# Attention outputs made transposed, with the probabilities scaled before they are turned

### What is the reference?

```python
scores = jnp.einsum('bhqd,bhkd->bhqk', Q, K) / math.sqrt(DH)
attn = jax.nn.softmax(scores + mask[None, None], axis=-1)
out = jnp.einsum('bhqk,bhkd->bhqd', attn, V)
out = out.transpose(0, 2, 1, 3).reshape(b, l, H * DH)
out = _lora_proj(out, wo, oA, oB, lora_scale)
```

### What was edited?

The probabilities are multiplied by the reciprocal row sums (new step D, on ScalarE in the loop and on VectorE in the last step) before their transposition T. The product O then takes V as the stationary operand, 64 of the 128 dimensions at a time, and the transposed probabilities as the moving one, so that its result has dimensions on partitions and queries on columns. The scaling of outputs and the transposition X on TensorE, with their buffer, are gone; ScalarE's X reads O's result. The lists of the engines are put in another order, and in the last step a small square root (R) comes ahead of T 2 on ScalarE.

```diff
@@ -27,20 +27,19 @@
 
 
 
-PE_STEP = [("S", 0), ("Q", 0), ("Q", 1), ("V", 0), ("Q", 2), ("T", 0), ("T", 1), ("G", 0),
-           ("Q", 3), ("O", 0), ("O", 1), ("S", 1), ("V", 1), ("P", 0), ("Q", 4), ("X", 0),
-           ("X", 1), ("G", 1), ("Q", 5), ("T", 2), ("W", 0), ("W", 1), ("V", 2), ("T", 3),
-           ("Q", 6), ("O", 2), ("O", 3), ("V", 3), ("X", 2), ("X", 3), ("G", 2), ("Q", 7),
-           ("W", 2), ("W", 3)]
-
-ACT_STEP = [("A", 0), ("E", 0), ("E", 1), ("V", 0), ("T", 0), ("T", 1), ("GH", 0), ("O", 0), ("O", 1),
-            ("V", 1), ("E", 2), ("X", 0), ("X", 1), ("E", 3), ("PH", 0), ("GH", 1), ("T", 2),
-            ("V", 2), ("T", 3), ("O", 2), ("O", 3), ("V", 3), ("X", 2), ("X", 3), ("GH", 2),
+PE_STEP = [("S", 0), ("Q", 0), ("Q", 1), ("V", 0), ("Q", 2), ("G", 0), ("Q", 3), ("T", 0),
+           ("T", 1), ("S", 1), ("V", 1), ("O", 0), ("O", 1), ("P", 0), ("Q", 4), ("G", 1), ("Q", 5),
+           ("W", 0), ("W", 1), ("T", 2), ("T", 3), ("V", 2), ("Q", 6), ("O", 2), ("O", 3),
+           ("V", 3), ("G", 2), ("Q", 7), ("W", 2), ("W", 3)]
+
+ACT_STEP = [("A", 0), ("E", 0), ("E", 1), ("V", 0), ("D", 0), ("D", 1), ("GH", 0), ("T", 0), ("T", 1),
+            ("V", 1), ("E", 2), ("X", 0), ("X", 1), ("E", 3), ("PH", 0), ("D", 2), ("D", 3),
+            ("GH", 1), ("T", 2), ("T", 3), ("V", 2), ("X", 2), ("X", 3), ("V", 3), ("GH", 2),
             ("GR", 0)]
 
-DVE_STEP = [("M", 0), ("M", 1), ("QA", 0), ("QA", 1), ("QA", 2), ("G", 0), ("N", 0), ("N", 1),
-            ("QA", 3), ("M", 2), ("M", 3), ("P", 0), ("QA", 4), ("XL", 0), ("XL", 1), ("G", 1),
-            ("QA", 5), ("W", 0), ("N", 2), ("W", 1), ("N", 3), ("QA", 6), ("XL", 2), ("XL", 3),
+DVE_STEP = [("M", 0), ("M", 1), ("QA", 0), ("N", 0), ("QA", 1), ("N", 1), ("QA", 2), ("G", 0),
+            ("QA", 3), ("M", 2), ("M", 3), ("P", 0), ("XL", 0), ("XL", 1), ("QA", 4), ("N", 2),
+            ("G", 1), ("QA", 5), ("N", 3), ("W", 0), ("W", 1), ("QA", 6), ("XL", 2), ("XL", 3),
             ("G", 2), ("QA", 7), ("W", 2), ("W", 3)]
 
 POOL_STEP = [("A", 0), ("QB", 1), ("GL", 0), ("QB", 3), ("PG", 0), ("PL", 0), ("GL", 1), ("QB", 5),
@@ -49,29 +48,28 @@
...
+            (1, "R", 0), (1, "T", 2), (1, "T", 3), (1, "X", 2), (1, "ZR", 0), (1, "X", 3),
+            (1, "U", 0), (1, "ZK", 0), (1, "ZK", 1), (1, "U", 1)]
+            (0, "W", 1), (0, "QA", 6), (0, "QA", 7), (0, "XL", 2), (0, "XL", 3), (1, "M", 0),
+            (1, "M", 1), (0, "W", 2), (1, "N", 0), (1, "D", 0), (0, "W", 3), (1, "N", 1),
+            (1, "D", 1), (1, "M", 2), (1, "M", 3), (1, "XL", 0), (1, "XL", 1), (1, "N", 2),
+            (1, "D", 2), (1, "W", 0), (1, "N", 3), (1, "D", 3), (1, "W", 1), (1, "ZV", 0),
...
@@ -578,7 +575,7 @@
             act.sem_inc(lora_hi, 1)
             for kept in fill_kept:
                 act.sem_inc(kept, 1)
-            act.sem_inc(o_kept, 2)
+            act.sem_inc(p_scaled, 2)
 
             def split_lora_hi(n, used):
 
@@ -712,25 +709,30 @@
                                                   bias=neg_max[:, n % 2, b:b + 1],
                                                   accum_out=row_sum[:, n % 2, b:b + 1])
                         last.then_inc(exped, 1)
+                    if kind == "D":
+                        act.wait_ge(exped, unit + 1)
+                        act.wait_ge(summed, unit + 1)
+                        for b in range(4):
+                            last = act.activation(probs[:, n % 2, b * 128:b * 128 + 128],
+                                                  probs[:, n % 2, b * 128:b * 128 + 128],
+                                                  ACT.Identity, scale=row_inv[:, n % 2, b:b + 1])
+                        last.then_inc(p_scaled, 1)
                     if kind == "T":
                         act.wait_ge(p_turned, unit + 3)
                         act.activation(probs_t[:, n % 2], UNIT_BANK[n][:, :], ACT.Copy) \
                             .then_inc(p_kept, 1)
-                    if kind == "O":
+                    if kind == "X":
                         act.wait_ge(o_ready, unit + 1)
-                        act.wait_ge(summed, unit + 1)
-                        result = UNIT_BANK[n]
-                        for b in range(4):
-                            last = act.activation(o_norm[:, n % 2, b * 128:b * 128 + 128],
-                                                  result[:, b * 128:b * 128 + 128], ACT.Identity,
-                                                  scale=row_inv[:, n % 2, b:b + 1])
-                        last.then_inc(o_kept, 1)
-                    if kind == "X":
-                        act.wait_ge(o_turned, unit + 1)
+                        if n % 2 == 0:
+
+                            act.wait_ge(w_ready, unit + 1)
                         act.activation(o_hi[:, n % 2], UNIT_BANK[n][:, :], ACT.Copy) \
                             .then_inc(oh_kept, 1)
                     if kind == "U":
                         hi_of_up(n, 16)
+                    if kind == "R":
+
+                        act.activation(small[:, 84:85], id_sb[:, 0:1], ACT.Sqrt)
                     if kind == "ZR":
                         root_after(n)
                     if kind == "ZK":
@@ -1001,7 +1003,7 @@
                                           axis=AX.X, op=ALU.max, negate=True).then_inc(maxed, 1)
                     if kind == "N":
                         dve.wait_ge(exped, unit + 1)
-                        dve.wait_ge(o_kept, unit + 1)
+                        dve.wait_ge(p_scaled, unit + 1)
                         dve.reciprocal(row_inv[:, n % 2], row_sum[:, n % 2]).then_inc(summed, 1)
                     if kind == "XL":
                         dve.wait_ge(oh_kept, unit + 1)
@@ -1024,14 +1026,13 @@
                         variance_after(n)
                     if kind == "ZN":
                         normalise_after(n)
-                    if kind == "OS":
-                        dve.wait_ge(o_ready, unit + 1)
+                    if kind == "D":
                         dve.wait_ge(summed, unit + 1)
+                        view = probs[:, n % 2].rearrange("p (b k) -> p b k", b=4)
                         dve.tensor_tensor(
-                            out=o_norm[:, n % 2].rearrange("p (b d) -> p b d", b=4),
-                            in0=UNIT_BANK[n][:, :].rearrange("p (b d) -> p b d", b=4),
+                            out=view, in0=view,
                             in1=row_inv[:, n % 2].rearrange("p (b o) -> p b o", o=1)
-                            .broadcast_to([128, 4, 128]), op=ALU.mult).then_inc(o_kept, 1)
+                            .broadcast_to([128, 4, 128]), op=ALU.mult).then_inc(p_scaled, 1)
                     if kind == "ZI":
                         dve.wait_ge(z_turned, 2)
                         if n == 0:
@@ -1326,18 +1327,17 @@
                                         if (b, ab, c) == (3, 1, 1):
                                             last.then_inc(scored, 1)
                     if kind == "T":
-                        pe.wait_ge(exped, unit + 1)
+                        if n == 0 and at:
+                            pe.wait_ge(rotated, p * 8 + 12)
+                            pe.wait_ge(w_added, p * 4 + 1)
+                        pe.wait_ge(p_scaled, unit + 3)
                         for b in range(4):
                             last = pe.transpose(UNIT_BANK[n][:, b * 128:b * 128 + 128],
                                                 probs[:, n % 2, b * 128:b * 128 + 128], id_sb[:, :])
                         last.then_inc(p_turned, 1)
                     if kind == "O":
-                        if n == 0:
-                            if at:
-                                pe.wait_ge(rotated, p * 8 + 12)
-                                pe.wait_ge(w_added, p * 4 + 1)
-                            if at:
-                                pe.wait_ge(v_moved[slot], half * 32 + 32)
+                        if n == 0 and at:
+                            pe.wait_ge(v_moved[slot], half * 32 + 32)
                         if not at and n % 2 == 0:
                             pe.wait_ge(v_late[group], 32)
                         pe.wait_ge(p_kept, unit + 1)
@@ -1345,22 +1345,14 @@
                         for b in range(4):
                             for c, source in enumerate((v_off, v_sb)):
                                 q0 = b * 128 + 64 * c
-                                last = pe.matmul(
-                                    result[64 * c:64 * c + 64, b * 128:b * 128 + 128],
-                                    probs_t[:, n % 2, q0:q0 + 64],
-                                    source[:, slot, group * 4 + b, head * 128:head * 128 + 128],
-                                    start=True, stop=True)
+
+                                for d in (0, 64):
+                                    last = pe.matmul(
+                                        result[d:d + 64, q0:q0 + 64],
+                                        source[:, slot, group * 4 + b,
```

(21 more changed lines are left out.)

### Where does the old version spend its time?

How to read it: one execution, slowest core, us unless ns; L and a number is a source line. 1 busy time by engine, 2 the same in 40 slices (tenths; PEclk the granted TensorE clock), 3 DMA queues, 4 the chain that set the end, 5 groups by cost and what they waited for, 6 DMA issues and landing times.

```text
span 450.4 us, 10269 instructions
## 1 busy us (share of the span) xinstructions
PE 434.4 (96%) x3895; PEld 382.8 (85%) x3895; DVE 291.9 (65%) x521; ACT 228.9 (51%) x643; POOL 206.2 (46%) x165
## 2 busy tenths in 40 slices
PE   7999988999999999999999999997999999999996
PEld 6887777889889889889888988886888888888885
DVE  3979555667567578478477475766965456666654
ACT  3452745455566456647456556556563343443421
POOL 0069997555456356365374452521332424334400
PEclk9799999999999999999999999999969999999999
DMA  8911520340330330330240031006020544342112
GB/s 239 355 59 36 119 100 2 89 131 0 89 128 0 87 128 0 81 135 0 41 155 20 10 79 42 1 3 189 22 71 15 130 118 129 81 125 85 48 47 93
DMA packets 15195, 36.95 MB, mean 82 GB/s; under 512 B 2368, under 2 KB 6912, under 8 KB 14720
## 3 DMA queue, kind: packets, MB, share of 16 engines
q1 hardware_dynamic: 15024, 36.59, 28.2%
q10 hardware_dynamic: 144, 0.00, 0.0%
HBM read 27.63 MB, written 1.08 MB: 64 GB/s over the span
## 4 chain that ended last, share of the span: by engine, by line
PE 83%; DVE 6%; DMA 4%; POOL 3%; ACT 1%; issue 1%; SPq 1%; DVEq 0%; POOLq 0%
PE bank L1160 54%; PE bank L1419 8%; PE bank L1320 6%; PE bank L1348 6%; PE bank L1331 3%; PE bank L1360 2%; DMA w_raw<-in_w_qkv 1%; DMA w_raw<-in_w_up 1%; DMA x_sb<-in_x 1%; PE bank L1447 1%; POOL w_lo L282 1%; PE bank L1178 1%; DVE res L879 1%; PE bank L1169 1%; DVE o_lo L1008 1%
## 5 line engine op out<-in xcount | busy, mean ns | idle before, releaser
L1160 PE MATMUL bank<-hi_t,w_hi 128*128 128x512 f32 x240 | 98.2, 409 | 2.2 <-DVE rot_b L871 1.0
L1160 PE MATMUL bank<-lo_t,w_hi 128*128 128x512 f32 x240 | 95.3, 397 | 0.0
L1160 PE MATMUL bank<-hi_t,w_lo 128*128 128x512 f32 x240 | 94.6, 394 | 0.0
L282 POOL TENSOR_TENSOR w_lo<-w_raw,w_hi 128x512 fp32r<-128x512 f32 x23 | 30.1, 1311 | 78.6 <-ACT w_hi L609 52.6
L710 ACT ACTIVATE probs<-probs,neg_max 128x128 f32<-128x128 f32 x128 | 49.7, 396 | 28.8 <-DVE neg_max L999 28.8
L1160 PEld LDWEIGHTS bank<-hi_t,w_hi 128*128 128x128 f32 x240 | 46.0, 192 | 11.5 <-DVE rot_b L871 1.4
L1160 PEld LDWEIGHTS bank<-hi_t,w_lo 128*128 128x128 f32 x240 | 45.8, 191 | 10.3
L1160 PEld LDWEIGHTS bank<-lo_t,w_hi 128*128 128x128 f32 x240 | 46.1, 192 | 6.7
L529 POOL TENSOR_TENSOR w_lo<-w_raw,w_hi 128x512 fp32r<-128x512 f32 x14 | 18.6, 1328 | 63.6 <-ACT w_hi L690 63.6
L1160 PE MATMUL bank<-wo_hi,o_hi 128*128 128x256 f32 x128 | 37.6, 294 | 3.2 <-DVE o_lo L1008 3.1
L996 DVE TENSOR_TENSOR probs<-bank,mask_sb 128x512 f32<-128x512 f32 x32 | 22.0, 686 | 27.1 <-PE bank L1320 27.1
(11 more groups left out here) (145 smaller groups left out, 1145.8 us busy)
## 6 DMA issues: line engine op xcount, KB each, us to landing
w_raw<-in_w_qkv SPq DMA_DIRECT2D x8, 768.0 KB, 4.9
v_off<-v_sb SPq DMA_DIRECT2D x7, 512.0 KB, 5.9
w_raw<-in_w_up SPq DMA_DIRECT2D x14, 256.0 KB, 4.3
lora_raw<-in_lora_pairs SPq DMA_DIRECT2D x9, 384.0 KB, 3.5
v_off<-v_sb SPq DMA_DIRECT2D x7, 448.0 KB, 4.0
x_sb<-gates SPq DMA_DIRECT2D x10, 256.0 KB, 3.9
wo_raw<-in_w_o SPq DMA_DIRECT2D x8, 256.0 KB, 5.0
wo_raw<-in_w_down SPq DMA_DIRECT2D x14, 128.0 KB, 4.1
```

The source lines that it names most:

```text
L282: eng.tensor_tensor(out=w_lo[:, slot, :, cols], in0=w_raw[:, slot, :, cols], in1=w_hi[:, slot, :, cols].bitcast(f32), op=ALU.subtract) \
L1160: last = pe.matmul(dst, lhs(a, at), rhs(b, at), start=n == 1, stop=n == 3 * len(contraction), **more)
```

### How long did it take before?

| | |
|---|---|
| median of 3 runs | 452.26 us (451.81 to 453.74) |
| profiled execution | 452.24 us, span 450.4 us |
| TensorE busy (PE) | 434.4 us, 96% |
| its weight loads (PEld) | 382.8 us, 85% |
| VectorE (DVE) / ScalarE (ACT) / GpSimd (POOL) | 291.9 / 228.9 / 206.2 us |
| PE busy from 80 to 290 us, the loop's steady part | 210.0 of 210 us |
| PE busy from 290 to 330 us, the tail's end | 36.25 of 40 us |
| granted TensorE clock | 0.985 in the mean |

### What was expected?

TensorE was taken to bound the kernel: 452.3 - 14 (output transposition) + 3 (cut product) + 1 (scaling waits) + 1 (last-step waiting) - 1 (earlier square root) = 442 us, 435 to 451 in 8 cases of 10.

### Faster or slower?

Change in run time: +0.71%.

The changed kernel takes 455.36 us (median of 16 runs, 450.99 to 456.82) against 451.80 us for the kernel before (median of 16 runs): a ratio of 1.0071, 95% interval 1.0048 to 1.0094. The profiled execution of the changed kernel has a span of 455.0 us, that of the kernel before 450.4; at 456.82 us it was the slowest of its 16, so the two profiles lie somewhat further apart than the medians.

A forecast was written before the change was run, and what follows sets the result against it.

The forecast's parts named there:

- the price of cutting up the product: Product with V on TensorE: x64 matmuls side by side take 1.9 us per two units, as before; 3 us in all allowed.
- the forecast's first premise: TensorE is busy without a gap from 80 to 290 us, so work it no longer does comes off the end.
- The strongest way to the other side: Product with V: halves load weights one after the other, 3.7 us instead of 1.9, total 467 us; slower by over 0.5%: 0.17.
- The transposition of the outputs: On TensorE, eight transpositions cost 0.87 us per two units; removing them saves 16 x 0.87 = 14 us.
- the scaling of the probabilities: ScalarE, ahead of T: projections fill TensorE's time, so almost no wait; 0.1 us a step, 1 us in all.

### Why was the prediction wrong: the code of TensorE's loop was not in the sum?

The forecast was 442 us, from 452.3 us before; the changed kernel took 455.4, where the kernel before took 451.8 beside it.

**Main cause.** The change cuts the product of probabilities and V into twice as many matmuls, so that TensorE's loop, whose body is two steps (a pair of heads each), grows from about 1,500 to about 1,700 matmuls and weight loads a round. At each of the two returns to the loop's head TensorE then stood still, for 3.32 and 4.38 us, waiting for nothing that the profile shows, and after the second it ran the next scores at half clock, 3.59 us instead of 1.91. With that loop alone written out in line, so that it never returns, the changed kernel took 442.9 us, 1.65% less than the kernel before where the change as made took 0.71% more: the returns cost 2.4%, about 11 us, of which the trace shows 3.3 + 4.4 us in the stops and 1.7 in the slow scores. Two more kernels bind the stops to the amount of code. The kernel before with its product cut up, and nothing else of the change, got two stops of 3.38 us and took 460.2 us, against 450.6. The changed kernel with the product in half as many, whole-array matmuls had none, though it took 470.5 us, since 32 such matmuls took 3.52 us where the 64 small ones had taken 2.02. That the engine waits for its instructions in these stops is inferred from the instruction queue: between 120 and 260 us, while the loop runs, the kernel before moved no packet and the changed one 17, one of them inside each stop. The profile shows no wait for code by name. Code that runs straight on did not stop: the written-out loop moved 32 packets in all, and TensorE stood for none of them at these places.

**The step that failed** is the price of cutting up the product, "If the two halves of the array load and multiply side by side, 64 take 32 x 58 ns = 1.9 us and nothing is lost", with 3 us allowed in all. As a statement on the array it held: 64 matmuls took 2.02 us per two units (a unit is 512 queries of one head) against 1.90 for the 32 before, 16 x 0.12 = 1.9 us in all. What it put at nothing, without a reason, is what twice the instructions do to the loop that holds them: about 11 us at its returns. With that the forecast's first premise failed too, that TensorE is busy without a gap in the loop, so that what it no longer does comes off the end: the gaps came with the change.

**The strongest way to the other side** was given as the two halves loading their weights one after the other, 467 us. That did not happen; the kernel was slower by another way, which the forecast did not name.

**What was right.** The transposition of the outputs left TensorE: 14 us forecast from the removal, less the product's growth. An undisturbed step fell from 35.5 to 34.3 us, where (14 - 1.9) / 8 = 1.5 us a step follow from the forecast saving and the measured growth, and the part behind the loop, with the tail, fell by 3.4 us. With TensorE's loop written out, and so without the stops, the changed kernel took 442.9 us, where 442 was forecast for the change. That this is so close is in part luck: the kernel before took 450.6 us beside it and not 452.3, so the fall was 7.7 us where 10 were forecast, and its first step was 1.2 us longer than before instead of shorter.

**What was mis-sized.** For the scaling of the probabilities, now ahead of their transposition, 0.1 us a step was allowed. In steady steps that was nearly so. In the first step, where new weights arrive late, ScalarE stood behind other copies in its list and TensorE waited 2.42 and 0.51 us for scalings and 2.14 us for transposed probabilities; the step took 2.7 us longer than before, with a granted clock of 0.87 in the mean of 13 us behind those waits. Two entries of ScalarE's list put in another order brought that step from 42.7 to 39.7 us, and the kernel to 452.0 us, still with both stops. How much of this is the order's is not settled: with the order unchanged and the loop written out the step took 41.1 us, at the full clock over those 13 us, and the times of the two orders are not apart beyond their noise. Another 1.9 us of the profiled difference lie ahead of the first scores, where both kernels do the same work; six other profiled executions reached their first scores at 44.3 to 44.8 us, this one at 46.7, so this most likely belongs to that one execution.

**What stays open** is the limit itself: it lies somewhere between the two loop sizes, and waits and register instructions, which the profile does not count, may take part in it. Whether it is the size of the loop alone, or also where the loop's code begins, was not tried. Why one stop is 3.3 and the other 4.4 us in the changed kernel was not tried either.

### What carries over to other kernels?

Where an engine's body is a loop that already holds many hundreds of instructions, count what a change adds to it: here 13% more matmuls and weight loads turned a free return into one of 3 to 4 us, more than the 2.5 us that the change saved in a round. The sign in a profile is an idle stretch "issue" at the loop's head, with packets on the instruction queue while the loop runs (17 here in a stretch where there had been none); the remedies seen here are fewer instructions in the body or code without the return. And work moved ahead of a step that feeds the busiest engine is better not queued behind copies that wait for late loads: in the first step here TensorE waited 5 us for such work, though what another order gains is not clear of the noise.

### What did the runs show of the hardware?

- Two halves of the array do work side by side, weight loads included: 64 matmuls of 64 stationary and 64 moving columns in 2.02 us are 32 ns each, where a lone stream of them had run at 58 ns. Over the whole array 32 matmuls of 128 stationary and 64 moving columns took 3.52 us, 110 ns each, though they move as few columns. The Trainium skill ("TensorEngine Tiling (Array Packing)", Key Properties) says that different tiles can load weights and multiply in parallel; the 32 ns agree.
- The Trainium skill ("Runtime: NRT & Kernel Launch", Instruction fetch mechanics) says that an engine's instruction memory is refilled in blocks of 16 KiB, that it holds 128 KiB or 2,048 instructions for TensorE, and that a taken branch to a page outside the window held makes the engine wait for a load. The packets here are of the size of such a block (0.61 MB in 37), and the stops at the loop's return, with a packet in each, agree. The same section speaks of a window of two pages only; against that, a round of some 1,500 matmuls and weight loads returned here without a stop, and with no packet between 120 and 260 us. No run here shows the 2,048. With TensorE's loop written out, the kernel before moved 0.20 MB of instructions between 120 and 260 us and the changed one 0.23 MB; that makes some 0.10 and 0.11 MB for a round of 71.1 and 68.6 us (an estimate), so the loop that stopped was reloaded although its code was, by this estimate, under 128 KiB.
- Behind a stop of 4.38 us TensorE's granted clock was at its lower level for the scores that followed (0.53 in the mean of 3.6 us); after the stops of 3.38 us in the kernel before with its product cut up, the scores took 1.98 us at the full clock, but after one of 3.30 us in the changed kernel with ScalarE's list reordered they took 2.63 us. So the lower clock came behind some of the stops, not all.
